# Expert-choice routing: top-k over two token halves, places counted by TensorE, gate steps in PSUM

**Trace summary.** One profiled execution on the slowest core, in us unless ns is written; L12 is line 12 of the kernel. 1 busy time (PEld: TensorE's weight loads), 2 busy tenths in 40 slices (PEclk: granted clock), 3 DMA queues, 4 the chain that ended last, 5 costly groups with the idle time before them and its releaser, 6 DMA issues.

```text
span 154.8 us, 4084 instructions; the slowest of 8 cores (151.2 to 154.8 us)
## 1 busy us (share of the span) xinstructions
PE 133.1 (86%) x1644; PEld 97.0 (63%) x1644; DVE 79.8 (52%) x237; ACT 73.9 (48%) x271; POOL 60.6 (39%) x56
## 2 busy tenths in 40 slices
PE   6698898895699988899367993999999999999991
PEld 2385453674475666555266883878687777868650
DVE  0427798737586535321698899010011969681022
ACT  3027988997393241540000386348472827456410
POOL 6610750742294599089999996000000000000000
PEclk9999789999999999985558998699999999999998
DMA  4999999999999999999993049967999998000001
GB/s 111 214 316 254 364 181 337 366 337 334 349 330 356 356 332 356 337 347 343 351 337 148 2 108 334 404 246 243 265 301 337 337 320 364 25 4 0 4 0 68
DMA packets 6658, 39.16 MB, mean 253 GB/s; under 512 B 928, under 2 KB 1584, under 8 KB 2160
## 3 DMA queue, kind: packets, MB, share of 16 engines
q1 hardware_dynamic: 6640, 38.91, 76.4%
HBM read 38.64 MB, written 0.26 MB: 251 GB/s over the span
## 4 chain that ended last, share of the span: by engine, by line
PE 58%; DVE 21%; ACT 8%; POOL 5%; DMA 3%; issue 2%; DVEq 0%; SPq 0%
PE ps L1161 19%; PE ps L1145 13%; POOL ring L730 4%; PE ps L351 3%; DMA ring<-attn_w 3%; ACT ring L616 3%; PE ps L468 3%; DVE region L978 3%; PE ps L1171 2%; PE ps L768 2%; DVE m L977 2%; PE ps L413 2%; DVE region L711 2%; PE ps L424 2%; PE ps L1071 2%
## 5 line engine op out<-in xcount | busy, mean ns | idle before, releaser
L730 POOL TENSOR_TENSOR ring<-ring 128x1024 bf16<-128x1024 f32 x20 | 37.2, 1898 | 2.3 <-DVE region L711 2.3
L1268 ACT ACTIVATE region<-ps,small 128x64 f32<-128x64 f32 x128 | 27.3, 364 | 10.2 <-PE ps L1145 10.2
L1161 PE MATMUL ps<-ring,region 128*64 128x256 f32 x256 | 29.2, 382 | 0.0
L1145 PEld LDWEIGHTS ps<-region,ring 128*128 128x128 bf16 x768 | 24.3, 100 | 2.9 <-issue 2.9
L1145 PE MATMUL ps<-region,ring 128*128 128x64 bf16 x768 | 25.4, 196 | 0.1
L1161 PEld LDWEIGHTS ps<-ring,region 128*64 128x64 f32 x256 | 17.8, 137 | 9.6 <-issue 1.1
L1234 DVE SCALAR_TENSOR_TENSOR region<-ps,gsl,region 128x256 bf16<-128x256 f32 x8 | 3.9, 484 | 35.0 <-ACT region L1276 27.9
L351 PE MATMUL ps<-identb 128*128 128x256 bf16 (+1 forms) x127 | 17.6, 283 | 4.0 <-DVE region L978 4.0
L730 DVE TENSOR_TENSOR ring<-ring 128x1024 bf16<-128x1024 f32 x12 | 15.5, 1379 | 0.0
L351 PEld LDWEIGHTS ps<-identb 128*128 128x128 bf16 x127 | 10.3, 112 | 5.9 <-issue 4.6
L616 ACT ACTIVATE ring<-ring,nmax 128x120 f32<-128x120 f32 x32 | 12.2, 384 | 2.2 <-DVE nmax L533 2.0
(11 more groups left out here) (206 smaller groups left out, 208.9 us busy)
## 6 DMA issues: line engine op xcount, KB each, us to landing
ring<-experts SPq DMA_DIRECT2D x32, 1024.0 KB, 24.4
ring<-ffn_w SPq DMA_DIRECT2D x2, 1024.0 KB, 11.7
region<-attn_w SPq DMA_DIRECT2D x1, 1024.0 KB, 14.0
ring<-attn_w SPq DMA_DIRECT2D x2, 376.0 KB, 6.4
ring<-lora_b SPq DMA_DIRECT2D x4, 80.0 KB, 9.0
xs<-x SPq DMA_DIRECT2D x1, 256.0 KB, 3.1
ring<-attn_w SPq DMA_DIRECT2D x1, 256.0 KB, 6.4
out<-xs SPq DMA_DIRECT2D x2, 128.0 KB, 1.8
```

Source lines behind the costliest of these rows:

```text
L730: eng.tensor_tensor(w1b[s][:, k, :, 0], w1[s][:, k, :], w1b[s][:, k, :, 1], ALU.subtract).then_inc(done, 1)
L1145: last = pe.matmul(bank(e % 4)[:, j * CAP:j * CAP + CAP], w1b[s][:, k, j * P:j * P + P, t], xg[:, k, i, e, :], start=(k == 0 and (t, i) == ...
L1161: last = pe.matmul(bank(4 + r % 2)[CAP * i:CAP * i + CAP, 0:D], h[:, e % 4, j, :], w2[e % SLOTS][:, j, :], start=(j == 0), stop=(j == EF - 1),
L1268: last = act.activation(h[:, e % 4, j, :], bank(e % 4)[:, j * CAP:j * CAP + CAP], ACT.Gelu_apprx_tanh, bias=b1T[:, e, j:j + 1])
```

**Starting point.**

| what | value |
|---|---|
| median of 3 runs | 156.97 us (155.81 to 157.65) |
| profiled execution, its own time | 156.61 us |
| its span, slowest core (151.2 to 154.8 over the cores) | 154.8 us |
| PE / DVE / ACT / POOL busy | 133.1 / 79.8 / 73.9 / 60.6 us |
| granted TensorE clock, mean of each core | 0.928 to 0.945 |
| affinities ready; first maximum; first one-hot (start) | 73.63; 74.86; 84.57 us |
| `first`, 48 products, at 92.08 us | 1.56 us |
| `second(0)` begins in the chain of waits | 99.64 us |
| PE busy from 99.6 to 152 us | 51.54 of 52.4 us |
| POOL's lowering ends | 95.21 us |

**Task.**

```python
x = x + jnp.tanh(g_xattn[1]) * _L1_xattn_ref(_layernorm(x, axis=-1), ctx_1024, ...)
x = x + jnp.tanh(g_ffn[1]) * _L1_ffn_ref(_layernorm(x, axis=-1), ...)
# _L1_ffn_ref, with b = 8, n = 256, D = 256, E = 16, DFF = 1024, CAP = 64
affinity_logits = jnp.einsum('bnd,ed->ben', x, gate_query) / jnp.exp(log_temp)
for _ in range(6):                                   # Sinkhorn
    t = t - logsumexp(t, axis=-2, keepdims=True)     # over the experts
    t = t - logsumexp(t, axis=-1, keepdims=True)     # over the tokens
gates, idx = jax.lax.top_k(jnp.exp(t), CAP)          # 64 tokens for each expert
expert_in = jnp.take_along_axis(x[:, None, :, :], idx[..., None], axis=2)
h = jax.nn.gelu(einsum('becd,edf->becf', expert_in, w1) + b1)
expert_out = jnp.einsum('becf,efd->becd', h, w2) + b2
out = out.at[..., idx].add(gates[..., None] * expert_out)
```

**Modification.** Top-k runs on 48 partitions x 128 tokens: rows 0 to 15 hold the first token half, rows 32 to 47 the second. Eight rounds give both sorted lists of 64. The greater of each element of one list and the mirrored element of the other make up the 64 greatest of all; the least of them is the threshold, spread to all token rows by PE. Two comparisons give 0/1 arrays in token order, and products with a triangular matrix (512 on its diagonal) and a matrix of ones count the places, so a chosen token has 513 to 576. The gate steps work in bank 3 of PSUM; chosen gates are made in token order and transposed by PE, instead of a scaled b2 and a masked product. `first(3)` goes ahead of `place_gates`. Each Sinkhorn half step has three identity products instead of two, and identity products stand in each round of top-k instead of 60 after the fourth. POOL builds the new constants early in the kernel.

```diff
@@ constants on POOL
-            pool.iota(slot_i, [[1, CAP]], base=1, channel_multiplier=0)
+            pool.iota(slot_i, [[1, CAP]], base=HELD, channel_multiplier=0)
...
+            pool.memset(earlier, 1.0)
+            pool.memset(oneb[:, :], 1.0)
+            pool.affine_select(out=earlier, ..., compare_op=ALU.is_ge, fill=0.0, ...)
+            pool.affine_select(out=earlier, ..., compare_op=ALU.not_equal, fill=float(HELD), ...)
+            pool.tensor_copy(tri[:, :], earlier)
@@ top-k on DVE
-            aff = bank(2)[0:E, 0:S]
-            src = aff
+            src = bank(2)[0:E2, 0:P]
+            upper, greater = bank(4)[0:E, 0:CAP], bank(4)[0:E, CAP:2 * CAP]
             for i in range(CAP // 8):
-                step(dve.max(m8[0:E, :], src))
-                step(dve.match_replace(out=wk[0:E, :], in_to_replace=m8[0:E, :], in_values=src, imm_value=-1.0), f"round{i}")
-                src = wk[0:E, :]
-            chosen = bank(5)[0:E, 0:S]
-            step(dve.tensor_scalar(chosen, wk[0:E, :], 0.0, None, ALU.is_lt))
-            step(dve.tensor_tensor_scan(posn[0:E, :], ones[0:E, :], chosen, 0.0, ALU.mult, ALU.add))
-            step(dve.tensor_tensor(posn[0:E, :], posn[0:E, :], chosen, ALU.mult), "places")
+                most = best[0:E2, 8 * i:8 * i + 8]
+                step(dve.max(most, src), f"max{i}")
+                if i < CAP // 8 - 1:
+                    step(dve.match_replace(out=wk[0:E2, 0:P], in_to_replace=most, in_values=src, imm_value=-1.0))
+                src = wk[0:E2, 0:P]
+            step(dve.tensor_copy(upper, best[32:32 + E, ::-1]))
+            step(dve.tensor_tensor(greater, upper, best[0:E, :], ALU.max))
+            step(dve.tensor_reduce(thr[0:E, :], greater, AX.X, ALU.min), "threshold")
             dve.wait_ge(route_pe, 3)
+            for i, op in enumerate((ALU.is_gt, ALU.is_equal)):
+                step(dve.tensor_tensor(above[:, :, i, :], affB, by_expert(bank(3, E)), op), f"above{i}")
+            pos, rd, aff, rest = (bank(3)[:, 32 * i:32 * i + 32]... for i in range(1, 5))
+            step(dve.tensor_reduce(vsum[:, :], bank(3)[:, SUMS:...]..., AX.X, ALU.add))
+            step(dve.reciprocal(rd[:, 0, :], vsum[:, :]))
+            dve.wait_ge(route_pe, 4)
+            step(dve.tensor_reduce(pos, ps[:, 5:5 + NT, 0:2 * E]..., AX.X, ALU.max), "places")
@@ gate steps on DVE, after onehot(3)
-            dve.reciprocal(rm[0:E, 0:1], bank(3)[0:E, ...])
-            step(dve.tensor_reduce(vsum[:, :], ...), "sums_read")
-            step(dve.reciprocal(rd[:, :], vsum[:, :]))
-            dve.tensor_scalar(b2[0:E, :], b2[0:E, :], rm[0:E, 0:1], None, ALU.mult)
-            dve.scalar_tensor_tensor(out=affm[0:E, :], in0=wk[0:E, :], scalar=0.0, in1=aff, op0=ALU.is_lt, op1=ALU.mult)
+            step(dve.tensor_tensor(aff, by_expert(rd[:, 0, :]), affB, ALU.mult))
+            step(dve.tensor_copy(affp[:, :, 0, :], aff))
+            step(dve.tensor_tensor(rest, aff, affp[:, :, 0, :], ALU.subtract))
+            step(dve.tensor_copy(affp[:, :, 1, :], rest))
+            dve.tensor_tensor(affp[:, :, 2, :], rest, affp[:, :, 1, :], ALU.subtract).then_inc(affp_ready, 1)
             taken(2)
-            step(dve.tensor_tensor(affB[:, :, :], affB[:, :, :], by_expert(rd[:, :]), ALU.mult))
-            step(dve.tensor_copy(affp[:, :, 0, :], affB[:, :, :]))
-            step(dve.tensor_tensor(affT[:, :, :], affB[:, :, :], affp[:, :, 0, :], ALU.subtract))
-            step(dve.tensor_copy(affp[:, :, 1, :], affT[:, :, :]))
-            dve.tensor_tensor(affp[:, :, 2, :], affT[:, :, :], affp[:, :, 1, :], ALU.subtract).then_inc(affp_ready, 1)
+            step(dve.scalar_tensor_tensor(out=chosen_gates, in0=pos, scalar=float(HELD), in1=affB, op0=ALU.is_ge, op1=ALU.mult))
+            step(dve.scalar_tensor_tensor(out=chosen_gates, in0=pos, scalar=float(HELD + CAP), in1=chosen_gates, op0=ALU.is_lt, op1=ALU.mult))
+            dve.tensor_tensor(chosen_gates, by_expert(rd[:, 0, :]), chosen_gates, ALU.mult).then_inc(affp_ready, 1)
             taken(3)
@@ Sinkhorn and top-k on PE
-                keep_busy(pe, 2, 4, 2)
+                keep_busy(pe, 3, 4, 2)
...
-                    keep_busy(pe, 2, 4, 2)
+                    keep_busy(pe, 3, 4, 2)
...
-            for n in range(NT):
-                last = pe.transpose(bank(2)[0:E, n * P:n * P + P], affB[:, n, :], ident[:, :])
+            pe.transpose(bank(2)[0:E2, 0:P], affW[:, 0:E2], ident[:, :]).then_inc(route_pe, 1)
+            pe.matmul(bank(3)[:, SUMS:SUMS + NT * E], ones[:, 0:P], affB, start=True, stop=True).then_inc(route_pe, 1)
+            for i in range(CAP // 8):
+                pe.wait_ge(route_dve, STEPS[f"max{i}"])
+                keep_busy(pe, 3, 7, 2)
+            pe.wait_ge(route_dve, STEPS["threshold"])
+            pe.transpose(bank(3, E), thr[0:E, :].broadcast_to([E, P]), ident[0:E, 0:E]).then_inc(route_pe, 1)
+            keep_busy(pe, 3, 7, 2)
+            pe.wait_ge(route_dve, STEPS["above1"])
+            for n in range(NT):
+                for t in range(n + 1):
+                    pe.matmul(bank(5 + n, 2 * E), tri[:, :] if t == n else oneb[:, :], above[:, t, :, :]..., start=(t == 0), stop=False)
+                for t in range(NT):
+                    last = pe.matmul(bank(5 + n)[:, E:2 * E], oneb[:, :], above[:, t, 0, :], start=False, stop=(t == NT - 1))
             last.then_inc(route_pe, 1)
-            pe.wait_ge(route_dve, STEPS["round3"])
-            keep_busy(pe, WARMUP2, 7)
-            pe.wait_ge(route_dve, STEPS["places"])
-            for n in range(NT):
-                last = pe.transpose(bank(3)[:, n * E:n * E + E], posn[0:E, n * P:n * P + P], ident[0:E, 0:E])
-            last.then_inc(route_pe, 1)
+            keep_busy(pe, 4, 7, 2)
@@ experts on PE
-                if e == 2:
-                    pe.wait_ge(affm_ready, 2)
                 if e == 3:
                     pe.wait_ge(g_ready, 4 * NT)
-                    pe.wait_ge(inverse_sums, 1)
-                    pe.wait_ge(route_dve, STEPS["sums_read"])
+                    pe.wait_ge(affp_ready, 2)
@@ place_gates
                 pe.wait_ge(affp_ready, 1)
                 pe.wait_ge(xg_dve, 3)
+                for n in range(NT):
+                    pe.transpose(bank(5)[0:E, S + n * P:S + n * P + P], chosen_gates[:, n, :], ident[:, :])
@@
             first(2)
+            first(3)
             place_gates()
-            first(3)
             selections(0)
-            pe.wait_ge(gsl_ready, 2)
@@ ACT
             act.wait_ge(gsl_ready, 2)
+            act.activation(affm[0:E, :], bank(5)[0:E, S:2 * S], ACT.Copy).then_inc(affm_ready, 1)
```

More of the change, by code:

```diff
@@ L60, in build @@
         wqm = sb("wqm", [P, KT])
-        rm, rd, m8 = sb("rm", [P, 1]), sb("rd", [P, E]), sb("m8", [P, 8])
-        affB, affT = sb("affB", [P, NT, E]), sb("affT", [P, NT, E])
+        tri, oneb = sb("tri", [P, P], BF16), sb("oneb", [P, P], BF16)
+        above = sb("above", [P, NT, 2, E], BF16)
+        chosen_gates = sb("chosen_gates", [P, NT, E])
+        affW = sb("affW", [P, NT * 2 * E])
+        affB = affW[:, :].rearrange("p (n i e) -> p n i e", n=NT, i=2)[:, :, 0, :]
         affp = sb("affp", [P, NT, 3, E], BF16)
@@ L125, in build @@
         E1, PT1 = c([NT, C]), c([NT, P])
-        ones, wk, posn, KT_ = (c([S]) for _ in range(4))
+        ones, wk = c([S]), c([S])
+        best, thr = c([CAP]), c([1])
+        c([S - CAP - 1])
+        KT_ = c([S])
         tn, KB = c([NT, 3, E]), c([NT, 3, E])
@@ L192, in build @@
             "wq_mean", "wq_centred", "gq_sum", "gq_centred"))
-        inverse_sums = signal("inverse_sums")
         tn_ready, tnT_mm, emax_ready, nbias_ready, kt_ready, k_mm, k_ready = (signal(n) for n in (
@@ L301, in build @@
         AB = (5, 1)
-        CONSTS, CONSTS_LATER = 5, 9
+        CONSTS, CONSTS_LATER, CONSTS_RANKS = 5, 9, 14
+        HELD = 512
         def greatest(dve, i, w, cut):
@@ L369, in _ @@
             pool_rstd(pool, 0)
-            pool.iota(slot_i, [[1, CAP]], base=1, channel_multiplier=0).then_inc(consts, 1)
+            pool.iota(slot_i, [[1, CAP]], base=HELD, channel_multiplier=0).then_inc(consts, 1)
             pool.memset(Vpad, 0.0).then_inc(consts, 1)
@@ L374, in _ @@
             pool.tensor_copy(identb[:, :], ident[:, :]).then_inc(consts, 1)
+            earlier = M1[:, :, :].rearrange("p k c -> p (k c)")[:, 0:P]
+            pool.memset(earlier, 1.0).then_inc(consts, 1)
+            pool.memset(oneb[:, :], 1.0).then_inc(consts, 1)
+            pool.wait_ge(consts, 11)
+            pool.affine_select(out=earlier, in_=earlier, compare_op=ALU.is_ge, fill=0.0,
+                                         base=-1, pattern=[[1, P]], channel_multiplier=-1).then_inc(consts, 1)
+            pool.wait_ge(consts, 12)
+            pool.affine_select(out=earlier, in_=earlier, compare_op=ALU.not_equal, fill=float(HELD),
+                                         base=0, pattern=[[-1, P]], channel_multiplier=1).then_inc(consts, 1)
```

(82 more changed lines are left out.)

**Outcome.** New time over old: 0.965, so faster.

The changed kernel took 0.965 of the time before, interval 0.954 to 0.977. The ratio leaves out executions in which some cores ran at a lower clock and the time was longer, of the changed kernel's four (150.88, 151.52, 153.88, 154.14 us) the last two; against the 156.51 us that the kernel before took over four runs it stands for 5.4 us less. The medians over all four are 152.70 and 156.51 us. The profiled execution took 150.88 us, with a span of 149.0 us on the slowest core against 154.8 us.

A forecast was written before the change was run, and what follows sets the result against it. One dependent chain, not an engine's total, was taken to set the time. Top-k 2.3, gate steps 3.0 and Sinkhorn 0.7 summed to 6.0 us, from 156.97 to 151.0 us; range 149.0 to 153.8.

The forecast's parts named there:

- Top-k, forecast at 2.3 us: Top-k on DVE: rounds take 5.3 us instead of 7.7, other steps swapped, so the first one-hot comes 2.3 us earlier.
- the term for the shorter rows: Top-k rounds over 128 instead of 256 elements: 0.71 us a round instead of 0.96.
- The gate stage, forecast at 3.0 us: Gate steps with operands in PSUM and b2 scaling gone: 3.0 us saved, less two new transposes already taken off.
- That DVE would be done before PE needs the gates: Gate steps: DVE should finish before PE needs the result, ending PE's 2.34 us stand.
- the three terms: Savings in top-k, gate steps and Sinkhorn, summed as 2.3 + 3.0 + 0.7 = 6.0 us.
- Sinkhorn, forecast at 0.7 us as a weighted guess: Third filler in Sinkhorn half steps: some 1.5 us won if the clock holds, weighted to 0.7 us.
- a third filler still about fits a 0.63 us half step: Sinkhorn: three filler products still about fit a half step of 0.63 us at full clock.
- the case that the clock is lost: Sinkhorn: if three fillers do not hold the clock, each costs 0.1 us more in every slow half step.
- The strongest way to the other side: Clock lost through top-k: gathers and experts +3.5 us, Sinkhorn 1.1 us, slow gate steps +3; about 159 us; slower, chance 0.04.

**Why the prediction was right, and what it had mis-sized.**

**The main cause of the 3.5%.** Before the change the small DVE steps that make the gates ran on SBUF tiles while POOL lowered weights, and each was held until a POOL instruction ended: 1.8 us a step instead of 0.2. On all eight cores the gates were placed 0.5 to 0.8 us after POOL's last instruction, so what was saved ahead of them could not reach the end. With these steps in PSUM the gates are ready while POOL still works (86.3 us on the mean core, POOL ending near 93.5), and the 1.0 us of Sinkhorn, the 2.8 us of top-k and the 2.5 us of the gate stage (from the first one-hot matrix to the first second-layer products) all arrive: the first second-layer products start 6.2 us earlier on the mean core, the slowest span is 5.8 us shorter and the time 5.4 us (ratio 0.965, 0.954 to 0.977). With the gate steps alone put back into SBUF the changed kernel took 1.022 of the time before; with that and POOL nearly idle (it lowered 8 of each 1,024 columns, and the rest was left out of the output), 0.968. The third identity product (filler) in each Sinkhorn half step alone on the old kernel gave 1.006, the gate steps in PSUM alone 0.992. The new top-k alone on the old kernel was not run, and neither were the dropped scaling of b2 and the new order of the fourth expert and the gates by themselves; but the PSUM steps alone, with the old scaling and order, already shortened the gate stage by 2.5 us.

**Top-k, forecast at 2.3 us: 2.8 measured.** One round of maximum and replacement over the shorter rows was estimated at 0.71 us and is 0.70. With the old top-k alone put back the stage took 2.4 us more, so the term for the shorter rows was right. The rest is a part that the sum left out: the old kernel's block of 60 filler products ran at half clock and could outlast the scan; it held the transposes of the places for 0.46 us on the mean core, up to 0.92 us.

**The gate stage, forecast at 3.0 us: 2.5 on the mean core.** That DVE would be done before PE needs the gates held: 87.7 us on the slowest core, against a fourth expert that starts near 89.7 us. The forecast took PE's wait of 2.34 us and the fourth expert's slow products (2.72 us instead of 1.56) from the slowest core. Only four cores had both; the other four waited 1.41 to 1.53 us and ran these products at full clock in 1.56 us. The stage went from 15.0 to 11.2 us from slowest core to slowest core, and from 12.6 or 12.7 to 11.2 us on those four.

**That the three terms add up.** In the sum 2.3 + 3.0 + 0.7 = 6.0 us they do, for a kernel that has all three parts: measured 2.8 + 2.5 + 1.0, 6.2 us to the first second-layer products. That the total is so near is in part luck, as top-k gave 0.5 us more and the gate stage 0.5 us less than forecast. What the prediction did not see is the condition under which they add, and for each of the two parts that were tried alone it did not hold. The fillers alone on the old kernel gave nothing (1.006): the time became waiting for the gates, and after the longer wait the fourth expert ran below full clock on seven cores instead of four. The gate steps in PSUM alone gave 1.2 us by the ratio; taken out of the new kernel, they cost 5.7% of the old time. The trace before told it: the cast took 1.8 us beside POOL and 0.18 us after POOL's end. The prediction used this as a price, not as a tie to POOL's end.

**Sinkhorn, forecast at 0.7 us as a weighted guess: 1.0 measured.** The forecast let the fillers hold the clock with 1.5 us for it. They held it on all eight cores, where with two it fell to 0.5 on all eight. But it said that a third filler still about fits a 0.63 us half step, and that missed: eight half steps took 5.8 us, 0.725 each, so the held clock gave 1.0 us instead of 1.5. Its price for the case that the clock is lost was also too low, 0.1 us for each slow half step: on the two cores of other kernels that lost the clock with three fillers a half step took 1.22 us, against 1.01 us with two. With two fillers alone put back into the changed kernel Sinkhorn took 8.84 us. The mean span was 2.8 us longer, but only some 0.9 us of that were the clock; the larger part, 1.7 us more than in the changed kernel, were stops of PE inside the experts' products, told below.

**The strongest way to the other side**, a clock lost through top-k and into the gathers, and steps that still read SBUF staying slow, did not come. On four cores the clock did fall to 0.50 within top-k, but it was back at 1.00 before the gathers. The steps that still read one SBUF tile take their other operand from PSUM and were 0.18 to 0.19 us with POOL busy. In two of the other kernels one core of eight lost the clock in Sinkhorn in spite of three fillers.

**What to carry to other kernels.**

Before a saving is counted, look for what the next point where engines wait for each other is tied to: if an event falls a constant time after another engine's last instruction on every core, time saved on any other path into it is worth nothing until that tie is cut, and the longer wait can cost clock besides (here 1.006 of the time before). Small DVE steps between SBUF tiles beside a long stream of POOL work are such a tie, and an operand in PSUM cuts it; a step that is held back to back takes the length of POOL's instruction (1.8 us here), not its own (0.2 us). Undoing a part of a change and doing it alone can give very different prices (here 5.7% and 0.8%), so test both.

**What the runs showed of the hardware that was not expected.**

- A clock lost in Sinkhorn costs more with three fillers in each half step than with two: the two cores that lost it with three needed 11.4 and 11.5 us for Sinkhorn instead of 8.0, the cores with two 8.0 to 9.8 us. Three fillers in each half step held it on 38 of the 40 cores of the five profiled executions that had them; two held it on none of 24. The Trainium skill, "TensorE: Matmul & The Clock Gate", section "What's actually happening", has a clock of two levels, 1.2 and 2.4 GHz, set by how busy PE has been; the granted clocks of 0.50 and 1.00 agree.
- All-SBUF DVE operations on two tensors are held as the casts are (1.82 us for 128 x 32), while the scaling of b2, 16 x 256 and the same operation each time, took anything from 0.39 to 2.05 us by where it fell in POOL's instruction. POOL itself did not slow: its last 15 instructions take 27.9 us before and 27.8 after.
- PE stops in the middle of an expert's products with nothing waited for ("issue"). Parts of the chain of waits of core 5 after the change, with three such stops; the kernel's slowest core, 2, stops at the first two of these products for 0.44 and 0.29 us. Core 4 has none, and its span is 146.9 us.

```profile
111.25 0.95 PE ps L1168 x29
112.21 0.16 issue
112.37 2.13 PE ps L1168 x67
...
119.29 0.29 issue
...
126.46 0.60 issue
```

- These stops go with the loading of instructions. The page after has this row for the queue that brings them, 13 packets of 16 KB on a core:

```profile
q8 instruction: 13, 0.21, 0.6%
```

On core 5 such packets landed at 110.89, 118.19 and 125.72 us, and PE went on at 112.37, 119.57 and 127.06 us. The eight profiled executions have 93 stops of over 0.14 us from 85 us on. Every one ends 1.15 to 1.71 us after a packet landed, and they lie at the same few places of PE's program, some 256 of its recorded instructions (matmuls and weight loads) apart or a multiple of that. They add up to 0.5 us on the mean core after the change, 0.4 before and 2.2 with two fillers put back, which is why that kernel lost more than its clock explains. No run changed the loading itself, so the cause is read from this coincidence and not shown by an experiment; why some kernels meet it more is open.
